# Identity products in two waits of TensorE, in the first two attention stages

**Trace summary.** One profiled execution on the slowest core, in us unless ns is written; L12 is line 12 of the kernel. 1 busy time (PEld: TensorE's weight loads), 2 busy tenths in 40 slices (PEclk: granted clock), 3 DMA queues, 4 the chain that ended last, 5 costly groups with the idle time before them and its releaser, 6 DMA issues.

```text
span 836.7 us, 14270 instructions
## 1 busy us (share of the span) xinstructions
PE 748.5 (89%) x5375; PEld 481.2 (58%) x5375; DVE 602.2 (72%) x1059; ACT 510.3 (61%) x684; POOL 420.9 (50%) x496
## 2 busy tenths in 40 slices
PE   5776887888888999898899999899999999999995
PEld 2443343333333333233368887687888788878885
DVE  6889999999898999999466577857846644561223
ACT  2654998788888988788944556445443434343332
POOL 4352363434133222340875675667667466756663
PEclk9879999999999999899999999999999999999998
DMA  4001003000020000010000001311110020003000
GB/s 112 2 2 26 2 1 102 2 1 27 2 76 1 2 1 1 2 51 2 1 13 14 25 26 51 135 44 50 43 60 26 0 102 1 26 1 101 1 26 26
DMA packets 20164, 24.83 MB, mean 30 GB/s; under 512 B 3168, under 2 KB 18528, under 8 KB 19072
## 3 DMA queue, kind: packets, MB, share of 16 engines
q1 hardware_dynamic: 20096, 23.91, 9.2%
HBM read 20.17 MB, written 2.16 MB: 27 GB/s over the span
## 4 chain that ended last, share of the span: by engine, by line
PE 60%; DVE 25%; ACT 8%; issue 4%; POOL 3%; DMA 0%; DVEq 0%; ACTq 0%; POOLq 0%
DVE pmax L833 18%; PE pair L1625 7%; PE pair L1626 7%; PE pair L1627 7%; ACT pexp L920 5%; PE pair L1039 4%; PE pair L1590 4%; PE pair L1586 4%; PE pair L1587 4%; PE pair L1058 4%; PE pair L1619 3%; PE pair L1620 3%; PE tail L1079 2%; PE tail L1658 1%; PE tail L1017 1%
## 5 line engine op out<-in xcount | busy, mean ns | idle before, releaser
L833 DVE TENSOR_REDUCE pmax<-pair 128x2 f32<-128x1024 f32 (+3 forms) x296 | 307.6, 1090 | 25.1 <-PE pair L1039 12.9
L920 ACT ACTIVATE pexp<-pair 128x1024 bf16<-128x1024 f32 (+1 forms) x276 | 273.8, 1012 | 48.8 <-PE pair L1058 21.9
L1418 DVE TENSOR_TENSOR act<-act,pair 128x512 f32<-128x512 f32 x96 | 65.9, 687 | 145.4 <-ACT act L1322 144.8
L1248 POOL TENSOR_TENSOR hid<-act,hid 128x512 fp32r<-128x512 f32 x96 | 125.4, 1308 | 83.8 <-ACT hid L1294 83.7
L1294 ACT ACTIVATE hid<-act 128x512 fp32r<-128x512 f32 x96 | 60.5, 630 | 130.9 <-POOL act L1277 107.5
L1058 PE MATMUL pair<-qmt,kz 64*128 64x512 bf16 (+3 forms) x640 | 114.8, 359 | 25.7 <-DVE pmax L833 20.1
L1039 PE MATMUL pair<-kz,qt 64*128 64x512 bf16 (+3 forms) x640 | 115.8, 365 | 21.4 <-ACT pexp L920 10.5
L662 POOL CAST qtok<-negm 128x16 bf16<-128x16 f32 (+1 forms) x20 | 4.8, 240 | 217.3 <-DVE negm L846 203.9
L1277 POOL TENSOR_TENSOR act<-act,wb 128x512 f32<-128x512 f32 x62 | 81.9, 1322 | 42.9 <-DVE act L1418 42.7
L1322 ACT ACTIVATE act<-pair 128x512 f32<-128x512 f32 x96 | 57.0, 594 | 59.4 <-PE pair L1627 34.8
L1058 PEld LDWEIGHTS pair<-qmt,kz 64*128 64x128 bf16 x640 | 34.4, 93 | 89.0 <-issue 79.0
(11 more groups left out here) (226 smaller groups left out, 1464.6 us busy)
## 6 DMA issues: line engine op xcount, KB each, us to landing
wb<-router_rows SPq DMA_DIRECT2D x8, 1024.0 KB, 4.7
stage<-in_wg SPq DMA_DIRECT2D x8, 256.0 KB, 2.8
stage<-in_wu SPq DMA_DIRECT2D x8, 256.0 KB, 3.1
stage<-in_wd SPq DMA_DIRECT2D x8, 256.0 KB, 2.9
kz<-kstack SPq DMA_DIRECT2D x12, 128.0 KB, 2.5
out_x<-x SPq DMA_DIRECT2D x3, 512.0 KB, 3.5
x<-in_x SPq DMA_DIRECT2D x4, 256.0 KB, 3.3
stage<-in_w1t SPq DMA_DIRECT2D x2, 512.0 KB, 5.5
```

The lines of the kernel that those rows point to most:

```text
L833: ins = nc.vector.tensor_reduce(pmax[s % 2][:, R * t + pr:R * t + pr + 3:2, c], ps[:, :, at:at + w], AX.X, ALU.max)
L920: nc.scalar.activation(pexp[n % PEXP][:, :, 0:w], pair[score_no[it] % 3][:, :, 0:w], ACT.Exp, scale=DH ** -0.5).then_inc(S["exp_done"], 1)
L1248: g.tensor_tensor(hid[n % 3][1][:], act_s[n % 3][:], hid[n % 3][0][:].bitcast(F32), ALU.subtract).then_inc(S["lo_done"], 1)
```

**Starting point.**

- median of three runs: 837.5 us
- the profiled execution: 838.52 us, span 836.7 us
- busy: PE, VectorE (DVE), ScalarE (ACT), GpSimd (POOL): 748.5, 602.2, 510.3, 420.9 us
- chain that ended last: PE 60%, DVE 25%, ACT 8%, issue 4%, POOL 3%

**Computes.**

```python
# H, HKV = 16, 4;  D = 16;  x is 1 x 2048 x 256, bf16
q = (x @ Wq + bq); k = (x @ Wk + bk); v = (x @ Wv + bv)
q = q * cos + rotate_half(q) * sin;   k = k * cos + rotate_half(k) * sin
attn = einsum('bikgd,bjkd->bkgij', qg, k) * D ** -0.5      # causal mask
p = softmax(attn);   out = einsum('bkgij,bjkd->bikgd', p, v) @ Wo
```

**Change tried.** Two more series of products on the identity are issued on TensorE. Eight come behind the transposes of kT(0,2) and write the bank o_ps, which is not in use yet; twelve come ahead of exp(1,0) and write the bank misc, after it has been drained. Each product has 512 columns, and nothing reads what it writes; the waits ahead of them are on events that the program already had. The two series that were there are issued as before.

```diff
+FILLERS = {("xT", 0): 9, ("kT", 0, 0): 14, ("kT", 0, 2): 8, ("exp", 1, 0): 12}
...
-            def idle_products(n):
-
-                for _ in range(n):
-                    mm(pair[2][:, 0, :].rearrange("p (k n) -> p k n", k=TB), ident_b[:],
+            def idle_products(bank, it):
+
+                for _ in range(FILLERS[it]):
+                    mm(bank.rearrange("p (k n) -> p k n", k=TB), ident_b[:],
                        ident_b[:].unsqueeze(1).broadcast_to([P, TB, P]), start=True, stop=True)
 
             for it in items:
                 kind = it[0]
                 if it == ("xT", 0):
                     pe.wait_ge(S["ld_ident"], 16)
-                    idle_products(9)
+                    idle_products(pair[2][:, 0, :], it)
                 elif it == ("kT", 0, 0):
-                    idle_products(14)
+                    idle_products(pair[2][:, 0, :], it)
+                elif it == ("exp", 1, 0):
+                    pe.wait_ge(S["misc_drained"], sum(x in misc_no for x in plan1[:plan1.index(it)]))
+                    idle_products(misc, it)
...
                     m.then_inc(S["misc_full"], 1)
+                    if it in FILLERS and it[2]:
+                        pe.wait_ge(S["misc_drained"], misc_no[("kT", 0, 1)] + 1)
+                        idle_products(o_ps, it)
```

**Effect.** Run time stayed within half a per cent, down by 0.34%.

The changed kernel takes 834.60 us (median of 20 runs, 832.48 to 836.49), against 836.99 us before (20 runs, 835.71 to 839.77); the ratio is 0.9966, with a 95% interval of 0.9957 to 0.9974. The medians lie 2.4 us apart, the means (834.59 and 837.49) 2.9. The profiled executions differ by more: 832.92 us with a span of 831.1 us, against 838.52 and 836.7 us. The two profiled executions lie at 0.992 and 0.976, so each is beyond its kernel's mean, in opposite directions.

What follows compares the result with a forecast made beforehand. In the first 60 us VectorE was taken as the bound in most places, TensorE where at half clock. 837.5 - 1.96 - 1.0 = 834.5 us, put at 834.3 for possible gains from ScalarE's copies; range 830.5 to 838.0.

Steps and rivals of the forecast that it cites:

- no change beyond 0.5%: Whole kernel: the time stays within 0.5% of before, chance 0.63, against 0.30 for faster and 0.07 for slower.
- Both series fit into their waits: Waits of 2.21 and 4.06 us on TensorE: eight products take 1.8 us and twelve 2.7 us, so both fit.
- The clock then stays up behind both waits: Behind both waits: if the products keep TensorE busy enough, its clock stays at 2.4 GHz instead of half, 1.2 GHz.
- VectorE takes over as the bound, so only its idle time is won, 1.0 and 1.96 us: Behind the waits: TensorE's time halves, VectorE then bounds, and its idle time won is 1.0 us (first), 1.96 us (second).
- One sign behind the 1.0: Behind the first wait: VectorE's later idle gap of 0.58 us was said to show that maxima pieces came late.
- From 66 us VectorE is full and passes the gain on unchanged: From 66 us on: VectorE is full again, so the gain won earlier reaches the end unchanged.
- The two gains add up, 1.0 for the first series and 1.96 for the second: Whole kernel: both gains are subtracted from the time before, 837.5 - 1.96 - 1.0 = 834.5 us.
- The strongest way to slower: The clock still falls, only later; the 2.7 us delay and half clock where TensorE bounds outweigh the savings: 841 us.

**Why the prediction was right, and in which steps it was not.**

The change makes the kernel 0.34% faster: 834.60 us against 836.99 in the medians, 834.59 against 837.49 in the means, ratio 0.9966 (0.9957 to 0.9974). The prediction was 834.3 us, in the range from 830.5 to 838.0, with no change beyond 0.5% as the likeliest case; the time lies there. The main cause is TensorE's granted clock. It stays at 2.4 GHz in places where it was at 1.2 GHz before, and the mean over the span rises from 0.979 to 0.988. Over 128 runs of all the kernels tried, among them 45 of the kernel before, a straight line through time and mean clock falls by 3.6 us per 0.01 of clock (correlation -0.90). By it the 26 runs of the changed kernel (mean clock 0.9876) should be 3.2 us below the 45 of before (0.9786), and their mean times, 834.43 and 837.65 us, are 3.2 us apart. The line holds within one kernel too: over the 45 runs of before alone it falls by 3.4 us per 0.01 (correlation -0.83). With the same number of products and the same waits, but 128 columns in place of 512, the kernel took 836.99 us (ratio 1.0002): it is TensorE's busy time in the waits that counts. Of the gain in time, the eight products in the first wait bring nearly all. With them alone the mean of 12 runs was 834.68 us, against 834.43 for both series; with the twelve in the second wait alone the kernel took 837.41 us, against 837.42 for the kernel before alongside. So the forecast time came out right in part by luck, as the first three points below hold and the two behind them do not.

Point by point:

- *Both series fit into their waits.* Right. They took 1.89 and 2.76 us, in waits of 2.21 and 4.06 us, and left 0.49 and 1.47 us of them. Real work was delayed by the second series, but as foreseen it was done before the wait ended.
- *The clock then stays up behind both waits.* Right in both traces of the changed kernel: 1.00 from 29 to 33 us (0.57 before) and from 46 to 57 us (0.50 to 0.55 before).
- *VectorE takes over as the bound, so only its idle time is won, 1.0 and 1.96 us.* Right in kind, and nearly in size: measured between the same instructions of VectorE, 0.82 us are won from 25.55 to 48.38 us and 2.25 us from 48.38 to 63.86 us. One sign behind the 1.0 was misread: VectorE's idle time of 0.58 us ahead of 36.11 us was taken for the mark of late maxima pieces, but at full clock it is still 0.54. What went were idle times of 0.22 and 0.49 us ahead of 29.99 and 34.31 us. TensorE's half clock over some 10 us behind the second wait was worth only those 2.25 us.
- *From 66 us VectorE is full and passes the gain on unchanged.* This is the step that failed as a rule. It held in both traces of the changed kernel (24.32 and 24.33 us between VectorE's instructions that stand at 63.86 and 88.18 us before, against 24.32). With the second series alone the same stretch took 26.96 us: the clock fell at 63 and at 80 us, VectorE waited for TensorE there, and all that had been won was gone (837.41 us, ratio 0.9998). With 24 products in place of 12 in the second wait, and the first series kept, the clock fell in the same two places and the stretch took 26.90 us. With the second series alone and 21 more products in eight waits between 60 and 81 us these falls stayed away, the stretch took 24.33 us, and the kernel 835.45 us (ratio 0.9969, 0.9957 to 0.9980); what the 21 bring without the second series was not measured. VectorE being nearly full hides a slow TensorE only while TensorE at half clock still keeps up.
- *The two gains add up, 1.0 for the first series and 1.96 for the second.* Wrong for the time. The first series alone gave 834.66 us (0.9966) and in a second set of runs 834.72 us (0.9963): all of the gain, though 0.8 us was what the first stretch gives. The second gave nothing alone, and on top of the first 0.25 us in the mean times, which is within the noise. Both traces of the changed kernel have both local gains and lose neither, but they are of two of its fastest executions, with a clock of 0.992 against a mean of 0.988. That the sum meets the median of all runs is therefore luck as far as its terms go.
- *The strongest way to slower: the clock falls all the same, only later, 841 us.* That is what happened with the second series alone, but it cost what had been won, not more: 837.41 us. The changed kernel itself stayed below that in all of its 26 runs (832.48 to 836.49).

The falls of the clock are not in the same places from one execution to the next. The kernel with the first series alone, run twice, had its clock down until about 56 us in one trace and only until 50 us in the other. In the same program at its start, 17 products of 512 columns ran at the slow pace in the trace of the changed kernel and 9 in the trace of before. The Trainium skill says in "TensorE: Matmul & The Clock Gate", section "What's actually happening", that the window in which the chip judges TensorE's activity runs freely and is not started by the kernel, and that the number of slow products at a kernel's start therefore changes from run to run. The counts of 17 and 9 agree with that; that the falls in the middle of this kernel move for the same reason is not shown.

What stays open: why the first series alone reaches the time of the whole change. Its two traces have no falls near 350 and 425 us, where the trace of before had them, and these falls were worth about 1.4 and 1.5 us (VectorE's starts in the traces of before and of the changed kernel lay 2.78 us apart at 349 us and 4.22 at 360, 4.05 at 424 and 5.58 at 440). But the one trace of the second series alone has none there either, so that does not explain the difference. Nor does the mean clock explain all of it: with 0.984 the first series alone should by the straight line be 2.0 us below the runs of before, and it is 3.0 below. Open is also whether the falls at 63 and 80 us belong to a kernel or to an execution. The second series alone had them and the changed kernel had not, with the same idle times of TensorE ahead of 63 us (0.40, 0.39, 1.01 and 0.81). In both traces of the changed kernel the clock had first come up at 16.4 us, in the seven other traces between 7.0 and 8.9 us. Two traces of a kernel cannot tell how often each fall comes, and no trace of one of the longer runs of the changed kernel was taken.

**What to carry to other kernels.**

- Products that nobody reads, put into a wait of TensorE, are worth, in the stretch behind the wait, only the idle time that the slow TensorE had caused on the engine that bounds (here 3.1 us by 64 us, for a half clock over some 14 us). The same number of products with a quarter of the columns brought nothing.
- Look at the stretches behind. Here, with one wait filled, the clock fell later, behind shorter idle times, and the gain was lost there; with those filled too the gain was there. Measure each series alone and read the granted clock of the next 40 us, before adding up gains.
- Mean granted clock and time of each run, side by side, tell whether a difference of 0.3% is likely the clock's, to about 1 us here. One pair of traces does not, since the falls move from one execution to the next: the profiled pair differed by 5.6 us, the medians by 2.4.

**What the runs showed of the hardware that was not expected.**

The first 18 us, which are the same program in both kernels, did not run at the same clock. Both kernels have two older series of products on the identity there, of 9 and 14. Before, the fourteen took 3.19 us. In the profiled execution after they took 4.78 us: the first eight started 0.43 us apart, the others 0.21. The nine took 4.02 us in both. The rows are of after:

```profile
3.91 4.02 PE L973 MATMUL pair<-ident_b 128*128 128x512 bf16 x9 [3.91 <-DMA ident_b<-in_ident_b]
...
13.21 4.78 PE L973 MATMUL pair<-ident_b 128*128 128x512 bf16 x14
```

The trace's record of the granted clock agrees with that, once one knows where it begins. Its first entry, at 1.00, stands at 8.89 us before and at 16.42 us after. Ahead of it there is no entry, and the windows show 1.00 there all the same (rows of after):

```profile
3.00:8.00 5.00, 4.02 (x9) 1.19 (x9) 3.60 (x18) 0.00 (x0) 2.82 (x4) 1.00 0.64 168
10.00:15.00 5.00, 4.44 (x13) 1.52 (x14) 3.24 (x17) 2.47 (x5) 1.06 (x2) 1.00 0.71 198
```

So a PEclk of 1.00 near the start of a trace can mean that nothing was recorded. There the time of a product of known width is the better measure.

Nor do the older series act alike on what follows. Before, the clock was down to 0.50 from 20 to 22 us; in the profiled execution after, whose fourteen products ran longer and later, it stayed at 1.00 from 19 to 25 us. VectorE's reduction into negm, with which the first stretch begins, still came 0.41 us later there than before, 25.96 against 25.55 us.
